# A graph layer's update stage with turned vector pairs, vector sums a block late, and records loaded a stage early

**Profile.** How to read it: one execution, slowest core, us unless ns; L and a number is a source line. 1 busy time by engine, 2 the same in 40 slices (tenths; PEclk the granted TensorE clock), 3 DMA queues, 4 the chain that set the end, 5 groups by cost and what they waited for, 6 DMA issues and landing times. The chain is left out here.

```text
span 1153.3 us, 23794 instructions
## 1 busy us (share of the span) xinstructions
PE 1015.3 (88%) x7538; PEld 863.4 (75%) x7538; DVE 956.2 (83%) x1620; ACT 730.0 (63%) x2040; POOL 896.1 (78%) x755
## 2 busy tenths in 40 slices
PE   0389988387998899899899899989999999999998
PEld 0389978387998898898899888975666666666665
DVE  8989862477977787778778787867999999999997
ACT  4425322565766666676666666626888888888884
POOL 2058867577777777777777777749999999999996
PEclk9979999599999999999999999996999999999998
DMA  6011432998666666666666666643333333333330
GB/s 161 0 31 46 119 85 61 136 256 237 181 179 178 180 183 179 180 178 181 178 181 179 180 179 181 183 122 76 85 84 85 84 84 84 84 84 84 84 85 9
DMA packets 96173, 148.48 MB, mean 129 GB/s; under 512 B 54281, under 2 KB 71876, under 8 KB 96092
## 3 DMA queue, kind: packets, MB, share of 16 engines
q0 software_dynamic: 29440, 100.86, 31.0%
q1 hardware_dynamic: 66652, 46.62, 18.3%
HBM read 134.42 MB, written 13.01 MB: 128 GB/s over the span
## 5 line engine op out<-in xcount | busy, mean ns | idle before, releaser
L767 POOL DMA_INDIRECT Z<-table,idx x434 | 424.6, 978 | 134.3 <-issue 119.4
L823 PE MATMUL G_part<-Z,O 128*125 128x192 f32 x1736 | 462.6, 349 | 68.5 <-DVE G L856 42.6
L823 PEld LDWEIGHTS G_part<-Z,O 128*125 128x125 f32 x1736 | 265.1, 193 | 81.8 <-issue 44.8
L824 PE MATMUL G_part<-Z,O 128*125 128x96 f32 x1736 | 314.2, 263 | 0.0
L824 PEld LDWEIGHTS G_part<-Z,O 128*125 128x125 f32 x1736 | 312.2, 192 | 0.0
L794 ACT ACTIVATE O<-node_numbers,rec_all 128x250 f32<-128x250 f32 x434 | 194.5, 495 | 181.4 <-PE G_part L824 181.3
L972 ACT ACTIVATE pairs<-agg,hs 125x64 f32<-125x64 f32 x784 | 201.7, 337 | 0.0
L797 ACT ACTIVATE O<-O,one 128x500 f32<-128x500 f32 x217 | 154.5, 712 | 7.1
L1137 POOL TENSOR_TENSOR q<-hs,agg 125x1024 f32<-125x1024 f32 x75 | 142.3, 1924 | 13.7 <-ACT agg L960 11.5
L838 DVE TENSOR_TENSOR rv<-Z,rec_all 128x192 f32<-128x192 f32 x217 | 77.7, 358 | 88.7 <-DMA Z<-table,idx 85.0
L844 DVE SCALAR_TENSOR_TENSOR Z<-Z,rec_all 128x160 f32<-128x160 f32 x434 | 146.0, 377 | 0.0
(11 more groups left out here) (168 smaller groups left out, 1374.3 us busy)
## 6 DMA issues: line engine op xcount, KB each, us to landing
hb<-h0t_dram SPq DMA_DIRECT2D x50, 500.0 KB, 6.0
Z<-table,idx POOLq DMA_INDIRECT x434, 3.5
table<-tab SPq DMA_DIRECT2D x25, 154.0 KB
hx_sb<-in_x SPq DMA_DIRECT2D x1, 1750.0 KB
h_dram<-h_sb SPq DMA_DIRECT2D x1, 1750.0 KB
hs<-h_dram SPq DMA_DIRECT2D x25, 70.0 KB
out<-res SPq DMA_DIRECT2D x25, 70.0 KB
rec_dram<-zeros SPq DMA_DIRECT2D x1, 1302.0 KB, 7.3
```

Of the source, the lines that this page charges most:

```text
L767: pool.indirect_dma_start(Z[:, slot, j, 0:TW], None, table, bass.IndirectOffsetOnAxis(ap=idx[:, t:t + 1], axis=0)).then_inc(gathered[slot] ...
L823: pe.matmul(to, of, Z[:, slot, j, 0:GW], start=j == 0, stop=False)
L824: last = pe.matmul(to[:, M0:D], of, Z[:, slot, j, TW:ZW], start=False, stop=j == GT - 1)
```

**Old kernel.**

| what | value |
|---|---|
| time, median of 3 | 1150.78 us (1150.3 to 1153.76) |
| profiled execution: its time, its span | 1155.16 us, 1153.3 us |
| busy: TensorE, VectorE, ScalarE, GpSimd | 1015.3, 956.2, 730.0, 896.1 us |
| mean granted TensorE clock | 0.959 |
| data moved | 148.48 MB, 129 GB/s over the span |
| DMA share in slices of the update | three tenths, 84 or 85 GB/s |
| GpSimd gathers, 434 | 424.6 us busy, 978 ns each, 119.4 us of idle put down to issue |

**Reference program.**

```
h = relu(layernorm(x))                           # (3125, 160): 64 scalars, 32 vectors of 3
x0, x1 = split(h[col])                           # 50000 edges
msgs = [x0*e0@wm000 + (x1.e1)@wm110 + x0@lm0,  x0@wm011*e1 + x1*e0@wm101 + x1@lm1]
a0, a1 = split(segment_sum(msgs, row))           # per node
u0 = (einsum('eu,ev,uvw->ew', x0, a0, wu000)
      + einsum('euk,evk,uvw->ew', x1, a1, wu110) / sqrt(3)) / sqrt(64*64 + 32*32)
u1 = (einsum('eu,evk,uvw->ewk', x0, a1, wu011)
      + einsum('euk,ev,uvw->ewk', x1, a0, wu101)) / sqrt(2*64*32)
out = x + h + [u0 + x0@lu0, u1 + x1@lu1]
```

**Change tried.** In the update, the vectors of h are stored turned (`h1t_dram`) in the first stage, and loaded for each block repeated over 32 partitions (`h1b`, 12,000 bytes a partition); ScalarE makes a copy of the sums' vectors repeated four times, TensorE turns it, and GpSimd multiplies the two into `qT`, which TensorE sums directly: 24 chunks (three k times eight) in place of eight turned ones. `W101` and `W011` become one `W1` on 128 partitions; a product step now makes half of the outputs of both kinds, one kind a bank. `prod` has two buffers, GpSimd adds the kinds for 28 outputs in two pieces (`WP` = 28 for 16), and VectorE sums these one block later. In the first stage, h goes to device memory by blocks, four buffers for turned blocks replace two, six of the 25 table blocks are made at the first two lists, and the first two pieces of the records are loaded and their indices made before the stage ends.

```
-        NTC = NC - HC
+        NTC = C0 - HC
+        UL = P // M1
+        QC = 3 * C1
+        NSUM = HC + QC + NTC
+        HM = M1 // 2
+        WP = M1 - 4
...
+        TURNS = 4
...
+        FIRST_RELUS = 4
+        FIRST_TURNS = (1, 6)
...
         def turned_after(i):
-            return [b for b in range(NB) if 2 + b * (NL - 2) // NB == i]
+            if i < 2:
+                return list(range(FIRST_TURNS[0] * i, FIRST_TURNS[i]))
+            rest = NB - FIRST_TURNS[1]
+            return [FIRST_TURNS[1] + k for k in range(rest) if 2 + k * (NL - 3) // rest == i]
...
                 for b in range(NB):
+                    slot = b % TURNS
+                    sp.wait_ge(s["h_ready"], 2 * b + 2)
+                    for r0, r1 in SPLITS:
+                        sp.dma_start(hv[r0:r1, b, :], h_sb[r0:r1, b, :]).then_inc(s["h_stored"], 16)
+                        sp.dma_start(tv[r0:r1, b, ZH:TW], h_sb[r0:r1, b, M0:D]).then_inc(s["vectors_stored"], 16)
                     sp.wait_ge(s["hT_copied"], 2 * b + 2)
                     sp.dma_start(h0t_dram[b, :, :], hT[:, slot, :]).then_inc(h0T_stored[slot], 16)
+                    for k in range(3):
+                        sp.dma_start(h1t_dram[b, :, k, :], h1T[k * M1:(k + 1) * M1, slot, :]).then_inc(h0T_stored[slot], 16)
...
+                for r in range(RING):
+                    sp.wait_ge(scattered[r], 16 * SPLIT * ((NL - r + RING - 1) // RING))
+                for c in range(EARLY):
+                    load_records(sp, c)
...
# update, TensorE
-                        last = pe.transpose(psA[0:M1, 1, 0:B], Gs[:, slot, D:GW], idn)
+                        pe.transpose(psA[0:M1, 0, 3 * B:4 * B], Gs[:, slot, D:GW], idn)
+                        for k in range(3):
+                            last = pe.transpose(psA[:, 0, k * B:(k + 1) * B], a1s[:, slot, k, :], idn)
...
+                def products(b, slot, i):
+                    if not isinstance(b, int) or b > 0 or i > 0:
+                        pe.wait_ge(u["T_used"], 4 * b + 2 * i)
...
+                    for part in range(2):
+                        cols = slice(part * outs, (part + 1) * outs)
+                        for kind in (1, 0):
+                            rows = slice(0, M0) if kind else slice(M0, P)
+                            of = a0T if kind else h0T_u
+                            last = pe.matmul(psT[0:B, kind, cols], of[rows, slot, :],
+                                             W1[rows, i * HM + part * HM // 2:i * HM + (part + 1) * HM // 2, :]
+                                             .rearrange("p w u -> p (w u)"), start=True, stop=True)
...
+                        pe.wait_ge(u["pairs_by_pool"], 2 * b + 2)
+                        for at in range(QC * c // (NQ + 1), QC * (c + 1) // (NQ + 1)):
+                            sum_chunk(qT[:, slot, at // 3, at % 3, :], C0 + at // 3)
# update, GpSimd
                 def make_pairs(b, slot):
+                    for f in range(2):
+                        pool.wait_ge(h1b_in[f], b * 64 + 64)
...
+                        pool.tensor_tensor(qT[:, slot, cs, :, :].rearrange("p c k n -> p c (k n)"),
+                                           h1b[:, cs, :, :].rearrange("p c k n -> p c (k n)"),
+                                           a1r[:, slot, None, :, :].rearrange("p c k n -> p c (k n)").broadcast_to([P, C1 // 2, 3 * B]),
+                                           ALU.mult).then_inc(u["pairs_by_pool"], 1)
...
+                def add_kinds(b, slot, i):
+                    pool.wait_ge(u["T_used"], 4 * b + 2 * i + 2)
+                    ws = slice(HM, WP) if i else slice(0, HM)
...
# update, VectorE, one step
                 def step(b, slot):
+                    vector_products(b, slot, 0)
+                    if not isinstance(b, int) or b > 0:
+                        vector_sums(b - 1, 1 - slot)
+                        finish(b - 1, 1 - slot)
                     vector_products(b, slot, 1)
+                    own_sums(b, slot)
                     if not last:
                         make_pairs(b + 1, 1 - slot)
-                    vector_products(b, slot, 0)
-                    vector_sums(b, slot)
-                    if not isinstance(b, int) or b > 0:
-                        finish(b - 1, 1 - slot)
-                    last_sums(b, slot)
# update, queue of loads
+                def load_h1b(b, f):
+                    for i in range(UL):
+                        rows = h1t_dram[bass.ds(b, 1), i * C1 + f * C1 // 2:i * C1 + (f + 1) * C1 // 2].rearrange("b c k n -> b (c k n)")
+                        sp.dma_start(h1b[i * M1:(i + 1) * M1, f * C1 // 2:(f + 1) * C1 // 2, :, :].rearrange("p c k n -> p (c k n)")[:, None, :],
+                                     rows[None, :, :].broadcast_to([M1, 1, C1 // 2 * 3 * B])).then_inc(h1b_in[f], 16)
```

More of the change, by code:

```diff
@@ L101, in gnn_layer, with load_records, make_indices @@
         gblk_i = sb("gblk_i", [P, NJ * P], i32)
+        rec_all = sb("rec_all", [P, NT, REC])
+        idx = sb("idx", [P, NT], i32)
+        LOADS = (0, 4, 16, 40, 80, 130, 180, NG)
+        EARLY = 2
+        recs_loaded = [sem(f"recs_loaded{i}") for i in range(len(LOADS) - 1)]
+        indices_made = sem("indices_made")
+        slots_of = rec_dram[0:DUMP, :].rearrange("r (j f) -> (r j) f", f=REC).rearrange(
+            "(g p j) f -> p g (j f)", p=P, j=GT)
+        def load_records(eng, c):
+            g0, g1 = LOADS[c], LOADS[c + 1]
+            eng.dma_start(rec_all[:, g0 * GT:g1 * GT, :].rearrange("p (g j) f -> p g (j f)", j=GT),
+                          slots_of[:, g0:g1, :]).then_inc(recs_loaded[c], 16)
+        def make_indices(eng, c):
+            eng.wait_ge(recs_loaded[c], 16)
+            ts = slice(LOADS[c] * GT, LOADS[c + 1] * GT)
+            eng.activation(idx[:, ts], rec_all[:, ts, 1], ACT.Copy).then_inc(indices_made, 1)
         s = {n: sem(n) for n in (
@@ L178, in gnn_layer @@
         nrm = eb("nrm", [B, 4, NB])
-        hT = eb("hT", [M0, 2, B])
-        h1T = eb("h1T", [V, 2, B])
+        hT = eb("hT", [M0, TURNS, B])
+        h1T = eb("h1T", [V, TURNS, B])
         TABS = 4
@@ L277, in _ @@
                         sp.dma_start(tv[r0:r1, b, 0:ZH], tab[r0:r1, b % TABS, 0:ZH]).then_inc(tab_stored[b % TABS], 16)
[L278 to L283, removed]
+                    if b == 13:
+                        sp.wait_ge(s["gblk_ready"], 1)
+                        sp.dma_start(gblk_dram.rearrange("j p -> p j"), gsm_i[:, :], allow_slow_non_contiguous=True
+                                     ).then_inc(s["gblk_stored"], 16)
+                    if b == 15:
+                        sp.wait_ge(s["gblk_stored"], 16)
+                        sp.dma_start(gblk_i[0:1, :], gblk_dram.rearrange("j p -> (j p)").rearrange("(o n) -> o n", o=1)
+                                     ).then_inc(s["gblk_loaded"], 16)
+                for r in range(RING):
+                    sp.wait_ge(scattered[r], 16 * SPLIT * ((NL - r + RING - 1) // RING))
+                for c in range(EARLY):
+                    load_records(sp, c)
+                sp.wait_ge(s["gblk_loaded"], 16)
+                sp.wait_ge(s["h_stored"], 32 * NB)
+                sp.wait_ge(s["vectors_stored"], 32 * NB)
                 for i in range(TABS):
                     sp.wait_ge(tab_stored[i], 32 * ((NB + TABS - 1 - i) // TABS))
-                for i in range(2):
-                    sp.wait_ge(h0T_stored[i], 16 * ((NB + 1 - i) // 2))
+                for i in range(TURNS):
+                    sp.wait_ge(h0T_stored[i], 64 * ((NB + TURNS - 1 - i) // TURNS))
             @block.gpsimd
@@ L446, in relu @@
                                    bias=nrm[:, 3, b:b + 1], scale=nrm[:, 2, b:b + 1]).then_inc(s["h_ready"], 1)
+                act.wait_ge(s["norm_ready"], 1)
+                for b in range(FIRST_RELUS):
+                    relu(b)
                 for i in range(NL):
@@ L460, in _ @@
                 copy_table(NB - 1)
+                for c in range(EARLY):
+                    make_indices(act, c)
             @block.tensor
@@ L694, in gnn_layer @@
         hb_in = sem("hb_in")
+        h1b_in = [sem("h1b_in0"), sem("h1b_in1")]
         sums = ExitStack()
[L697 to L700, removed]
+        W1_in = sums.enter_context(nc.sbuf_tensor("W1_in", [P, M1, M1], f32))
         Z = sums.enter_context(nc.sbuf_tensor("Z", [P, NSLOT, GT, ZW], f32))
@@ L708, in gnn_layer @@
             "numbers_made", "G_zeroed", "G_added", "one_hots", "products", "distances", "G_part_ready",
-            "rv_step", "indices_made", "weights_loaded", "weights_scaled")}
+            "rv_step", "weights_loaded", "weights_scaled")}
         gathered = [sem(f"gathered{i}") for i in range(NSLOT)]
         assert NSLOT % NPART == 0
[L712 to L716, removed]
         n_weights = []
@@ L725, in _ @@
             def _(sp):
[L726 to L729, removed]
+                for c in range(EARLY, len(LOADS) - 1):
```

(118 more changed lines are left out.)

176 lines of the change are left out of this document (65 added, 111 removed).

**Forecast.** It took VectorE and GpSimd to bound the update together, TensorE hardly less. About 20 us from 24 update blocks and 4 us from earlier loads and table blocks: 1150.8 - 24, near 1127 us, range 1110 to 1146.

**After the run.** The kernel now needs 3.3% less time.

The changed kernel took 1113.86 us (1113.31 to 1115.25) beside 1152.27 us for the kernel before: a ratio of 0.9667, 95% interval 0.9641 to 0.9692. Its profiled execution took 1113.31 us, with a span of 1111.5 us.

A forecast was written before the change was run, and what follows sets the result against it.

The forecast's parts named there:

- VectorE's relief: Update: VectorE reduces 3,456 elements for 4,608, 1.25 us a block off, about 0.15 us back, leaving some 13.25 us.
- GpSimd at 13.2 us: Update: two products of 1,500 at 3.35 us, additions of 3.4 and 2.6 us and the result's addition, some 13.2 us.
- TensorE has room if the two kinds overlap: Update: TensorE sums 56 chunks for 40, turns 19 for 25; has room if products on different array rows overlap.
- With some waits at the handovers I take 13.5 us a block: Update: engine loads of some 13.25 and 13.2 us plus waits make a block 13.5 us, 0.85 us less.
- The update's 20 us: Update: 0.85 us less a block over 24 blocks, about 20 us saved.
- Loading them a stage earlier, and making six of the table blocks early, should give 4 us more.: Before the gather stage: first record indices loaded a stage earlier and six table blocks made early save 4 us.
- The way to slower, DMA: Update: 1.54 MB more a block, about 200 GB/s, share near 0.87; at 15.2 us a block, near 1168 us; slower: 0.09.

**Why the prediction was right, and where its reasons were not.**

The forecast was 1127 us, 1110 to 1146 us, and the kernel took 1113.86 us for 1152.27 us before. The direction and the range held. The gain was 38 us for 24 us, and most of what was missing is in the first stage.

**Main cause.** Of the 41.8 us between the two profiled executions, 26.3 us are the update and 17.3 us the first stage; the gather stage gave back 1.8 us. In the update a block takes 13.37 us for 14.37 us, mainly because GpSimd adds the two kinds of products for 28 outputs instead of 16 and leaves VectorE 3.9 us of sums a block for 5.1 us. It can do so only since the turned pairs take it 6.2 us, where products and additions took 10.4 us: with the pairs made as before and the rest as changed, a block took 16.82 us and the kernel 1192.8 us, 39 us more than the kernel before beside it (1154.1 us). The larger share isn't the whole gain. With VectorE's own sums moved behind the next block's pairs, a block took 13.85 us with 16 outputs on GpSimd and 13.04 us with 28, so there the share is worth 0.8 us. No run shows by itself what makes 13.85 us of the 14.37 us of the kernel before; in that kernel GpSimd, VectorE and TensorE were busy 275.2, 274.7 and 274.2 of 280 us, and the change took work from all three.

**VectorE's relief, forecast at 1.1 us a block.** The forecast took 3,456 elements for 4,608 at 1.09 ns and gave back 0.15 us for more instructions, which left 13.25 us. VectorE's load came out at 12.88 us a block, so this step was right and a little cautious: it took the 1.1 us off the whole block of 14.35 us, and off VectorE's busy time of 14.0 us it gives 12.9 us.

**GpSimd at 13.2 us.** It was priced from the addition with plain operands, 3.35 us for each of the two products of 1,500; they took 3.12 us, and GpSimd's work comes to 12.7 us. Right in kind. The Trainium skill, "GPSIMD Engine Reference", section "3.1 Elementwise — side-by-side cycle accounting", gives about 2.6 cycles an element with two inputs. By that page's 1.2 GHz the product would take, as an estimate, some 3.25 us before fixed costs; the measured 3.12 us is a little under it, and the measurement decides.

**TensorE has room if the two kinds overlap.** They do overlap: in the changed kernel, products of 256 columns on the two halves of the rows start 0.01 us apart, and a step with both kinds takes 1.1 us, so 2.3 us a block, where the two separate steps took 2.0 us each. The Trainium skill, "TensorEngine Tiling (Array Packing)", section "Key Properties", says that tiles of the array run independently; the trace agrees. Without the overlap TensorE would have, as an estimate from these durations, 1.7 us more a block, 14.8 us in all and more than the 14.37 us of the block before; no run took the overlap away alone. And even with it there was little room. TensorE's load is 13.1 us of the 13.37 us, more than VectorE's 12.88 us, and with VectorE's own sums moved behind the pairs TensorE was busy all of 240 us, showed no wait and held the block at 13.04 us. The forecast put no figure on TensorE, and missed both that it is the fullest engine and that it stands in a loop that holds the block.

**"With some waits at the handovers I take 13.5 us a block."** The number was near (13.37 us), the reason for it was not. The forecast added up the engines' loads and put a margin on them. What holds the block is a loop between two engines: VectorE makes the next block's pairs (the 16 chunks of scalar products), TensorE's step starts with them and reaches its second products 6.9 us later, VectorE multiplies those in 3.46 us, makes its own sums in 0.87 us and the pairs after that in 2.14 us, 13.37 us. Two runs show it. With VectorE's own sums moved behind the pairs, and nothing else, a block took 13.04 us, then TensorE's own load, and the kernel 1106.0 us. And with GpSimd adding for only 16 outputs, so that the own sums in the loop took 3.35 us, a block took 17.4 us and the kernel 1211.4 us, though VectorE was busy only 226 us of 280; the same sums behind the pairs gave 13.85 us and 1125.4 us. So the share of sums that VectorE keeps costs far more in that place than its own time.

**The update's 20 us.** It was 26.3 us: 24 blocks at 1.00 us and 2 us at its ends, for 0.85 us forecast. A mis-sized term; the margin for waits, 0.25 us on the forecast load, was meant for waits and the load was 0.4 us lower.

**"Loading them a stage earlier, and making six of the table blocks early, should give 4 us more."** This is the step that failed in size: the first gather came 17.3 us earlier. The rows that the forecast rested on show only the last 2 us of the stage. TensorE sets the pace of the 26 lists, 5.13 us with a block of the table and 3.58 us without, and the six early blocks fall into time that it spent waiting for VectorE, 10.07 us in one piece, after which its third list ran at a granted clock of 0.59. With the blocks dealt as before and the rest as changed, the first gather came 10.7 us later and the kernel took 1122.0 us. The second part, 6.2 us, is a gap that the forecast didn't see: the store of h held the queue of transfers for some 11 us, and with two buffers for turned blocks two lists took 16.4 us for 10.3 us. With the bulk store put back, and the four buffers and the new order kept, the kernel took 1114.8 us: the small stores gave nothing. That the four buffers absorb the hold is argued from its length; no run took them alone. For the early load of the records there is only the trace: from the last list to the first gather it is 11.5 us for 14.7 us, and no run took it alone.

**The way to slower, DMA.** The share rose to 0.95 at 206 GB/s, above the 0.87 that was feared, and it cost next to nothing: in 260 us of the update the waits put down to a transfer are 0.5 us in all, and with the own sums moved the same transfers went at 208 GB/s in the shorter block. In the trace the loads of the repeated vectors are issued from 963.20 us on for products that start at 973.20 us, and land 5.6 us after their issue (median), so here the busy DMA wasn't late.

**What to carry to other kernels.**

Where two engines hand each other work in every round, add up the loop as well as each engine's load, and keep out of the loop whatever the other engine doesn't wait for: moving 0.87 us of sums behind the handover gave 7.9 us here, and of the 98 us that a larger share had cost in that place, moving it took back 86. Then look which engine is the fullest: here it was TensorE, on which the forecast had put no figure. Before pricing a change, read the pace of every stage that it touches, not only the end of it: TensorE's idle time in one place and its full load in another are worth a reordering. Relieving one engine pays through what it can then take over from the one that is full.

**What the runs showed of the hardware that was not expected.**

A wait of 2.7 us in every block was enough to have TensorE start each step at a granted clock of 0.78 and 0.73 and to stretch its part of the loop from 6.9 to 8.5 us; waits of 0.3 us left it at 1.00. The queue of transfers was held for 5.95 and 6.88 us by a single issue of the bulk store, while a small one took about 0.4 us. And with a DMA share of 0.95, kept up for 260 us of the update, the waits put down to a transfer were 0.5 us in all.
